# Layer norm, attention and feed-forward on eight cores: token tiles read in four pieces, first evictions shared between two engines, biases in one table of rows

**Profile.** One profiled execution on the slowest core, in us unless ns is written; L12 is line 12 of the kernel. 1 busy time (PEld: TensorE's weight loads), 2 busy tenths in 40 slices (PEclk: granted clock), 3 DMA queues, 4 the chain that ended last, 5 costly groups with the idle time before them and its releaser, 6 DMA issues.

```text
span 1004.6 us, 15925 instructions; the slowest of 8 cores (961.4 to 1004.6 us)
## 1 busy us (share of the span) xinstructions
PE 910.9 (91%) x6180; PEld 459.2 (46%) x6296; DVE 488.7 (49%) x657; ACT 229.4 (23%) x165; POOL 69.2 (7%) x88
## 2 busy tenths in 40 slices
PE   1598905999999999999999999999999989999997
PEld 1245402446656656666654434444444434444443
DVE  4538103064434343540005677677777767776421
ACT  1537200022222221010010022222222222222230
POOL 1000100000000000000001100000000000021124
PEclk9899956999999999999999999999999999999999
DMA  9999998459999999995359987576576599999999
GB/s 251 252 277 179 160 208 171 130 173 294 284 274 297 273 293 294 329 331 121 62 129 192 204 162 166 111 145 145 110 148 140 114 185 179 181 178 193 197 173 147
DMA packets 93945, 197.23 MB, mean 196 GB/s; under 512 B 40880, under 2 KB 57776, under 8 KB 77360
## 3 DMA queue, kind: packets, MB, share of 16 engines
q0 software_dynamic: 22720, 67.67, 43.7%
q1 hardware_dynamic: 25488, 103.03, 31.5%
q10 hardware_dynamic: 45664, 25.50, 9.2%
HBM read 214.03 MB, written 36.70 MB: 250 GB/s over the span
## 4 chain that ended last, share of the span: by engine, by line
PE 82%; another core or an unknown queue 6%; DMA 5%; DVE 2%; issue 2%; ACT 2%; ACTq 1%; DVEq 0%
PE pb L453 42%; PE sc L482 6%; PE pb L482 6%; PE pb L421 5%; PE sc L421 5%; DMA xt<-x_in 5%; PE pb L570 3%; PE pb L405 2%; PE sc L555 2%; PE sc L405 2%; PE sc L533 2%; PE sc L559 1%; PE pb L459 1%; PE pb L376 1%
## 5 line engine op out<-in xcount | busy, mean ns | idle before, releaser
L453 PE MATMUL pb<-xnT,w 128*128 128x512 bf16 x1964 | 457.6, 379 | 10.1 <-issue 8.3
L453 PEld LDWEIGHTS pb<-xnT,w 128*128 128x128 bf16 x2048 | 190.0, 98 | 221.1 <-issue 15.3
L742 ACT ACTIVATE ex<-sc 128x2048 bf16<-128x2048 f32 x64 | 120.1, 1877 | 338.6 <-PE sc L559 327.4
L910 DVE TENSOR_REDUCE mbuf<-sc 128x16 bf16<-128x2048 f32 x64 | 146.5, 2289 | 83.9 <-PE sc L533 83.9
L822 DVE TENSOR_TENSOR stage<-stage 128x1024 f32<-128x1024 f32 x64 | 78.3, 1226 | 137.6 <-DMA stage<-wq 137.6
L848 DVE SCALAR_TENSOR_TENSOR jb<-pb,fb_sb,jb 128x512 f32<-128x512 f32 x54 | 40.4, 747 | 99.8 <-PE pb L459 99.8
L482 PE MATMUL sc<-w,xnT 128*128 128x256 bf16 x512 | 76.9, 273 | 0.2 <-issue 0.2
L482 PE MATMUL pb<-w,xnT 128*128 128x256 bf16 x512 | 76.8, 273 | 0.0
L376 PE MATMUL pb<-w,xnT 128*128 128x512 bf16 x248 | 59.6, 400 | 10.9 <-ACT xnT L627 5.8
L405 PE MATMUL pb<-w,xnT 128*128 128x512 bf16 x126 | 30.0, 395 | 37.1 <-DVE qkev L764 37.0
L482 PEld LDWEIGHTS sc<-w,xnT 128*128 128x128 bf16 x512 | 49.4, 98 | 20.8 <-issue 3.3
(11 more groups left out here) (73 smaller groups left out, 597.0 us busy)
## 6 DMA issues: line engine op xcount, KB each, us to landing
stage<-wq SPq DMA_DIRECT2D x64, 1024.0 KB, 11.0
w<-wall POOLq DMA_DIRECT2D x48, 1024.0 KB, 12.9
out<-jb SPq DMA_DIRECT2D x54, 256.0 KB, 7.8
jb<-xr SPq DMA_DIRECT2D x51, 256.0 KB, 7.8
xt<-x_in SPq DMA_DIRECT2D x8, 1024.0 KB, 19.4
xt<-x_in ACTq DMA_DIRECT2D x8, 1024.0 KB, 25.2
out<-att POOLq DMA_DIRECT2D x5, 1024.0 KB, 19.6
out<-att POOLq DMA_DIRECT2D x8, 512.0 KB, 18.2
```

The source lines that it names most:

```text
L453: t.matmul(bank(6 + half), ring[slot][:, i * P:(i + 1) * P], xnT[:, i * TPC + half * 512:i * TPC + (half + 1) * 512], start=(i == 0), stop ...
L742: a.activation(ex[b % 2][:], sc[:], AF.Exp, scale=QSCALE).then_inc(s_exp, 1)
L910: v.reduce_max(mbuf[tile % 2][:].rearrange("p (g i u) -> p i g u", g=4, i=8)[:, n % 8], sc[:].rearrange("p (g u e) -> p g u e", g=4, u=4), ...
```

**Starting point.**

| | us |
|---|---|
| median of 3 runs, slowest core | 978.57 |
| lowest and highest run | 978.16, 1010.97 |
| profiled execution, span of its slowest core (core 0) | 1004.6 |
| spans of cores 1, 3, 5, 7 in it | 967.8, 961.4, 964.4, 964.9 |
| spans of cores 2, 4, 6 in it | 978.7, 979.2, 982.5 |
| TensorE busy on core 0 | 910.9 (91%) |
| VectorE, ScalarE, GpSimd busy on core 0 | 488.7, 229.4, 69.2 |

**Computes.**

```python
x = L0_attn_x                                   # (2, 4096, 4096) float32
xn = _layernorm(x, axis=-1)                     # eps 1e-5, no scale or shift
# attention: D = 128, 32 query heads, 8 key and value heads; softmax over HEADS, per token
q = jnp.einsum('bse,edh->bsdh', xn, Wq) + bq    # (.., 128, 32)
k = jnp.einsum('bse,edh->bsdh', xn, Wk) + bk    # (.., 128, 8)
v = jnp.einsum('bse,edh->bsdh', xn, Wv) + bv    # (.., 128, 8)
k = jnp.repeat(k, SCALE, axis=-1)
v = jnp.repeat(v, SCALE, axis=-1)
scores = jnp.einsum('bsdh,bseh->bsde', q, k) / np.float32(np.sqrt(D))
attn = jax.nn.softmax(scores, axis=-1)
out = jnp.einsum('bsde,bseh->bsdh', attn, v)    # reshaped to (.., 4096)
# feed-forward with adapters
y = jnp.einsum('bsd,od->bso', xn, weight) + bias
lo = jnp.einsum('bsr,bor->bso', jnp.einsum('bsd,brd->bsr', xn, A), Bw) * LORA_SCALE
x = x + out + y + jnp.where(use_lora, lo, jnp.zeros((), dtype=y.dtype))
```

**Change tried.** The token tiles are read in four pieces of 1024 columns, each with a semaphore of its own. Tiles 0 to 3 are issued by SyncE (pieces 0 and 2) and ScalarE (pieces 1 and 3), tiles 4 to 7 all by SyncE, tile 4 behind the landing of the third slab of weights. VectorE takes the moments of each piece as it lands. Normalization and transposes go by quarters of a tile. For tiles 0 to 3 VectorE evicts the first two banks of transposes and ScalarE the other two. TensorE transposes tiles 0 and 1 before the first keys, and tile 3 joins the tiles that are multiplied slab by slab. The key bias and the query biases come as rows of one table (48x1026), are split into three bf16 terms each by VectorE after tile 0, and are spread over the partitions by a matmul with ones; the key bias was a 128x1024 table before, and the query bias went by a sum on VectorE and a DRAM scratch. The small tables are joined into one.

```diff
+        def evicted(e, tt, k):
+
+            if tt < NDT and k < 2:
+                e.wait_ge(s_tvD, 2 * tt + k + 1)
+            elif tt < NDT:
+                e.wait_ge(s_tev, 2 * tt + k - 1)
+            else:
+                e.wait_ge(s_tev, 4 * tt + k + 1 - 2 * NDT)
+
+        def x_piece(e, tt, k):
+
+            e.dma_start(out=xt[tt % 3][:, 1024 * k:1024 * (k + 1)],
+                        in_=x_in[tt * P:(tt + 1) * P, 1024 * k:1024 * (k + 1)]).then_inc(s_xp[tt % 3][k], 16)
+
         block = ctx.enter_context(nc.Block())
 
 
         @block.sync
         def _(sy):
-            for tt in range(NT):
-                if tt >= 3:
-                    sy.wait_ge(s_nD, tt - 2)
-                sy.dma_start(out=xt[tt % 3][:, 0:2048],
-                             in_=x_in[tt * P:(tt + 1) * P, 0:2048]).then_inc(s_xl[tt % 3], 16)
+            for tt in range(4):
+                if tt == 3:
+                    sy.wait_ge(s_nD, 2)
+                    sy.wait_ge(s_nA, 2)
+                for k in (0, 2):
+                    x_piece(sy, tt, k)
+            for tt in range(4, NT):
+                if tt == 4:
+                    sy.wait_ge(s_w[2], 16)
+                sy.wait_ge(s_nD, 2 * (tt - 2))
+                sy.wait_ge(s_nA, 2 * (tt - 2))
+                for k in range(4):
+                    x_piece(sy, tt, k)
 
             for q in range(64):
                 if q == 0:
-                    sy.wait_ge(s_nD, 7)
-                    sy.wait_ge(s_nA, 7)
+                    sy.wait_ge(s_nD, 14)
+                    sy.wait_ge(s_nA, 14)
                 elif q == 2:
-                    sy.wait_ge(s_nD, 8)
-                    sy.wait_ge(s_nA, 8)
+                    sy.wait_ge(s_nD, 16)
+                    sy.wait_ge(s_nA, 16)
                 elif q >= 4:
                     sy.wait_ge(s_qsum, q - 3)
                 sy.dma_start(out=stage[q % 4][:], in_=wq_d[q]).then_inc(s_sg[q % 4], 16)
@@ -277,11 +291,12 @@
             g.dma_start(out=ident[:], in_=id_d).then_inc(s_id, 16)
             for s in range(4):
                 g.dma_start(out=ring[s][:], in_=wall[s]).then_inc(s_w[s], 16)
-            g.wait_ge(s_xl[0], 48)
-            g.wait_ge(s_xr[0], 48)
+            for k in range(4):
+                g.wait_ge(s_xp[0][k], 48)
             g.dma_start(out=ring[4][:], in_=wall[4]).then_inc(s_w[4], 16)
-            g.wait_ge(s_xl[1], 48)
-            g.wait_ge(s_xr[1], 48)
+            for k in range(4):
+                g.wait_ge(s_xp[1][k], 48)
+            g.wait_ge(s_bq3, 4)
             g.dma_start(out=ring[5][:], in_=wall[5]).then_inc(s_w[5], 16)
             for s in range(2, 4):
                 g.wait_ge(s_tr, 32)
...
@@ -353,11 +368,13 @@
         def _(t):
             t.wait_ge(s_id, 16)
             def transposes(tt):
-                t.wait_ge(s_nD, tt + 1)
-                t.wait_ge(s_nA, tt + 1)
                 for k in range(4):
+                    if k < 2:
+                        t.wait_ge(s_nD, 2 * tt + k + 1)
+                    else:
+                        t.wait_ge(s_nA, 2 * tt + k - 1)
                     if tt >= 1:
-                        t.wait_ge(s_tev, 4 * (tt - 1) + k + 1)
+                        evicted(t, tt - 1, k)
                     dst = bank(k).bitcast(BF16)
                     for c in range(8):
                         cc = 8 * k + c
@@ -368,7 +385,9 @@
 
                 if s == 0 and tt >= 4:
                     t.wait_ge(s_kqev, tt - 3)
-                t.wait_ge(s_tev, 4 * tt + s + 1)
+                evicted(t, tt, s)
+                if s == 0 and tt in (2, 3):
+                    t.wait_ge(s_kbc, 2)
                 if tt == 0:
                     t.wait_ge(s_w[s], 16)
                 for c in range(8):
@@ -381,13 +400,26 @@
                     mm.then_inc(s_pw, 1)
 
...
+            transposes(0)
+            transposes(1)
+            t.wait_ge(s_const, 1)
+            t.wait_ge(s_bq3, 4)
+            for b in range(2):
+                t.matmul(bank(6 + b), ones[32:35, :], bq3[32:35, b * 512:(b + 1) * 512],
+                         start=True, stop=True).then_inc(s_kb, 1)
+            first_keys(0, 0)
+            first_keys(1, 0)
+            transposes(2)
+            first_keys(2, 0)
             for tt in range(3):
-                transposes(tt)
-                first_keys(tt, 0)
-            for s in range(1, 4):
-                for tt in range(3):
+                first_keys(tt, 1)
+            transposes(3)
+            first_keys(3, 0)
+            first_keys(3, 1)
+            for s in range(2, 4):
+                for tt in range(4):
                     first_keys(tt, s)
-            for tt in range(3, NT):
+            for tt in range(4, NT):
                 transposes(tt)
                 for s in range(4):
                     first_keys(tt, s)
...
                 sb, k = q // 16, q % 16
                 if k == 0:
-                    t.wait_ge(s_bq3, 4)
                     for pr in range(4):
                         if sb == 0:
                             t.wait_ge(s_kqev, 11 + pr)
                         else:
                             t.wait_ge(s_qev, 4 * (sb - 1) + pr + 1)
-                        t.matmul(bank(QB + pr), ones[0:3, :],
-                                 bq3[0:3, sb * 256:(sb + 1) * 256].unsqueeze(1).broadcast_to([3, 2, 256]),
+                        t.matmul(bank(QB + pr), ones[0:12, :],
+                                 bq3[0:12, sb * 256:(sb + 1) * 256].unsqueeze(1).broadcast_to([12, 2, 256]),
                                  start=True, stop=False)
...
         @block.scalar
         def _(a):
             for tt in range(3):
-                a.dma_start(out=xt[tt][:, 2048:4096],
-                            in_=x_in[tt * P:(tt + 1) * P, 2048:4096]).then_inc(s_xr[tt], 16)
+                for k in (1, 3):
+                    x_piece(a, tt, k)
+                if tt == 0:
+                    a.dma_start(out=brows[0:48, :], in_=br_d).then_inc(s_br, 16)
...
                 if tt >= 2:
-                    a.wait_ge(s_nD, tt - 1)
+                    a.wait_ge(s_nD, 2 * (tt - 1))
                 a.activation(rst[tt % 2][:, 0:1], lnv[:], AF.Exp, scale=-0.5).then_inc(s_rstd, 1)
-                a.wait_ge(s_xr[tt % 3], 16 * (tt // 3 + 1))
                 a.wait_ge(s_nmr, tt + 1)
-                if tt >= 2:
-                    a.wait_ge(s_tr, 4 * (tt - 1))
-                a.activation(xn[tt % 2][:, 2048:4096], xt[tt % 3][:, 2048:4096], AF.Identity,
-                             bias=rst[tt % 2][:, 1:2], scale=rst[tt % 2][:, 0:1]).then_inc(s_nA, 1)
-                if tt + 3 < NT:
-                    a.wait_ge(s_nA, tt + 1)
-                    a.dma_start(out=xt[tt % 3][:, 2048:4096],
-                                in_=x_in[(tt + 3) * P:(tt + 4) * P, 2048:4096]).then_inc(s_xr[tt % 3], 16)
-                    if tt == 0:
-                        a.dma_start(out=bkb[:], in_=bk_d).then_inc(s_bk, 16)
-                        a.dma_start(out=cst[:], in_=cst_d).then_inc(s_small, 16)
-                        a.dma_start(out=bv[:], in_=bv_d).then_inc(s_small, 16)
-                        a.dma_start(out=bq[:], in_=bq_d).then_inc(s_small, 16)
-                        a.dma_start(out=fb[:], in_=fb_d).then_inc(s_small, 16)
-                        a.dma_start(out=lsi[:], in_=lsi_d).then_inc(s_small, 16)
-                        a.dma_start(out=bsel[:], in_=bsel_d).then_inc(s_small, 16)
-                for k in range(4):
+                for k in range(2, 4):
+                    a.wait_ge(s_xp[tt % 3][k], 16 * (tt // 3 + 1))
+                    if tt >= 2:
+                        a.wait_ge(s_tr, 4 * (tt - 2) + k + 1)
+                    a.activation(xn[tt % 2][:, 1024 * k:1024 * (k + 1)], xt[tt % 3][:, 1024 * k:1024 * (k + 1)],
+                                 AF.Identity, bias=rst[tt % 2][:, 1:2], scale=rst[tt % 2][:, 0:1]).then_inc(s_nA, 1)
+                if tt == 0:
+                    a.wait_ge(s_nA, 2)
+                    a.wait_ge(s_nD, 2)
+                    for k in (1, 3):
+                        x_piece(a, 3, k)
+                    a.dma_start(out=cst[:], in_=cst_d).then_inc(s_small, 16)
+                    a.dma_start(out=lsi[:], in_=lsi_d).then_inc(s_small, 16)
+                for k in range(2 if tt < NDT else 0, 4):
                     a.wait_ge(s_tr, 4 * tt + k + 1)
                     a.activation(xnT[:].rearrange("p (c t) -> p c t", t=TPC)[:, 8 * k:8 * k + 8, tt * P:(tt + 1) * P],
                                  bank(k).bitcast(BF16).rearrange("p (c t) -> p c t", t=P),
                                  AF.Copy).then_inc(s_tev, 1)
-                if tt == 5:
-                    a.wait_ge(s_bqs, 1)
-                    a.dma_start(out=scr_b.rearrange("j d -> d j"), in_=bqs[:],
-                                allow_slow_non_contiguous=True).then_inc(s_bqst, 16)
+                if tt == 1:
+                    for b in range(2):
```

(125 more changed lines are left out.)

**Predicted.** Transfers were taken to set the first 123 us, TensorE the limit from 200 us. Saving 8.5 us at best, set against a possibly late tile 4, was taken as 6.5 us and passed to the end: 972 us, 962 to 980.

**Effect.** The edit cost 4.5% of the run time.

| | before | after |
|---|---|---|
| median, slowest core, us | 978.58 (4 runs) | 1026.13 (4 runs, 1025.44 to 1027.48) |
| spans of the 8 cores in the profiled execution, us | 961.4 to 1004.6 | 1004.7 to 1025.6 |
| mean granted clock of the cores | 0.976 to 0.994 | 0.945 to 0.958 |

The ratio is 1.0453, 95% interval 1.0409 to 1.0497: slower by 47.6 us.

What follows compares the result with a forecast made beforehand.

Steps and rivals of the forecast that it cites:

- that pieces change nothing in the order of landing: First 123 us: transfers set the tiles' landing, and reading in pieces removes hardly any bytes; no delay of the first tiles was counted.
- the sum of bytes: Start of the kernel: five tiles and four weights, 18 MiB, are in when tile 4's right half lands at 73.84 us, 256 GB/s.
- tile 4 would come late behind the weights: Tile 4, sharing transfers with the fourth weights: if those land only at 74, tile 4 starts at 81 and the end is 116.
- that TensorE has no new wait at tile 4: Tile 4's transposes: start at 78 us instead of 80.37, following its last piece, with no other wait counted.
- The 4 us: Tile 4: estimated time from its last piece landing to its first transpose, as moments overlap the landing.
- every tile at the full clock (8.8 us): Last four tiles of the first keys: 1.79 + 6.99 = 8.8 us each, ending at 113 to 114 us instead of 122.6.
- what is saved in front reaches the end one for one: Behind the first 123 us: TensorE is the limit from 200 us on, so time saved ahead of it should shorten the kernel equally.
- the 8.5 that were forecast at best: First half of the keys: ends at 113 to 114 us instead of 122.6, a gain of 8.5 us at best.
- the gain forecast was 6.5: Whole kernel: 6.5 us taken as the gain, between 8.5 at best and an end of the first keys at 116 us.
- The 3.4 us of idle time: TensorE between 75 and 100 us: 3.4 us idle, expected to go because SyncE issues tiles 5 and 6 early.
- Tiles 5 and 6 did land early: Tiles 5 and 6: issued early by SyncE, so the 3.4 us of TensorE idle time between 75 and 100 us go.
- The strongest way to the other side: Tile 4, held back behind the weights, lands 8 us late and the kernel ends at 986 us; chance of slower 0.02.

**Why the prediction was wrong.**

**The main cause.** With the change the kernel took 1026.1 us instead of 978.6, and the larger part of that is TensorE's clock. On all eight cores it was granted 0.81 of full speed, between its two levels of 1.2 and 2.4 GHz, for some 160 us of work (104 to 264 us on core 4). A group of 32 matmuls took 8.40 us instead of 6.91, so 160 us held the work of 132: 28 us lost. What TensorE did before it: it paused at 50 to 60 us, ran, paused again at 89 to 94 us, and ran on. Each pause was taken away by itself, by reading the tiles in halves again or by moving the key biases of tiles 0 and 1 behind the normalization of tile 4:

| pauses | kernel | us | ratio |
|---|---|---|---|
| none | halves, key biases late | 978.08 | 0.9956 |
| second | halves | 985.9 | 1.0037 |
| first | key biases late | 991.01 | 1.0144 |
| both | the kernel after | 1026.13 | 1.0453 |
| first, and a second from idle work on VectorE | key biases late, 24 unused moments | 1025.66 | |

Added up, the two pauses would give 0.9956 + 0.0081 + 0.0188 = 1.0225; measured is 1.0453. The remaining 2.3%, 22 us, is more than the uncertainty of the ratios (0.3 to 0.6% each). It came only with both, and no core showed the 0.81 in the one profiled execution of each kernel with fewer pauses. So it is shown that the loss by the clock goes when either pause is taken away, and comes back when the second is made by other means (24 moments of VectorE ahead of tile 4's own, which nothing uses).

It is not shown that a core needs both. Cores 6 and 7 of the kernel after fell to 0.81 at 65 to 70 us, behind the first pause and ahead of the second, and so did cores 4 and 5 of the kernel with the idle work. Nor are the pauses enough: when the kernel was run again, cores 2 and 3 had both pauses and kept 1.00, and core 2 ended at 976.2 us, core 6 at 1024.0; and when the kernel before read its tiles in pieces, TensorE of all cores stood from 31 to 50 us and no core fell to 0.81 behind it. In one execution of the kernel before, of 1006.83 us and without a profile, cores 2 and 3 had mean clocks of 0.957 and 0.952, as low as in the kernel after. The pauses make the fall frequent; what decides it in a given execution is open.

The Trainium skill, TensorE: Matmul & The Clock Gate, under Seeing it yourself, tells of a current limiter that takes a die to 13/16 of the clock when a third core of it runs dense matmuls, and holds it while the load lasts. The level agrees with the trace (13/16 is 0.81). The condition does not: before the change eight cores ran densely at 1.00, and after it the clock came back at 264 us under the same load. It also fell by pairs of cores and not by dies.

**Account of core 4 after against core 2 before** (1025.6 and 978.7 us, 46.9 apart). The second half of the keys begins at 137.0 us instead of 122.6, 14.4 later. Of that 13.8 is the later start of tile 4 (94.14 instead of 80.37 us). The clock adds some 5 on the last three tiles (10.5 instead of 8.8 us each), and about as much falls away with the idle time that core 2 had ahead of tile 6. From 137 to 264 us the clock costs 127 x (1 - 6.91 / 8.40) = 22.5. At the start of the attention core 4 waits 14.0 us instead of 6.0:

```profile
PE sc L586 <- DVE mbuf L942: 8.4, 1, 8.4
PE sc L564 <- DMA qpl<-scr_q: 5.6, 1, 5.6
```

That is 8.0, and the three make 44.9 of 46.9.

**The step that failed first: that pieces change nothing in the order of landing.** The prediction took the landing of the tiles as set by the sum of bytes, and feared only that tile 4 would come late behind the weights. The opposite happened: the first tiles were late, and tile 4 was whole at 67.4 us instead of 73.8. In pieces of 1024 columns a packet of a token tile carries 3.6 KB instead of 7.2, with the packet counts of the queues still near one another, so weights took more of the bandwidth (the first land at 23.4 instead of 27.9 us) and the tiles less (tile 1 whole at 36 us instead of 21). With the halves put back alone, the packets are those of before and the kernel took 985.9 us. The Trainium skill, DMA: Bandwidth & Descriptors, under Queues, rings and completion order, says that an engine goes round-robin between its queues packet by packet. The near equal packet counts (491, 574 and 598 from 5 to 35 us) agree. Whether the row's size or the doubled number of transfers counts was not separated. The sum of bytes was off as well: it took 2 MiB for each slab of weights, and the trace counts 1 MiB. Five tiles and four slabs are then 14 MiB; the rest of the 18.8 MB moved by 74 us was mostly parts of tiles 5 and 6.

**The step that failed next: that TensorE has no new wait at tile 4.** The prediction had its transposes start at 78 us, 4 us behind the last piece; they started at 94.14, the largest miss in its sum. The 4 us were right: tile 2's last piece is there at 54.8 us and its transposes begin at 58.82. But the tile was not what was waited for. VectorE works in program order, and its key biases of tiles 0 and 1 stand ahead of the moments of tile 4. With tile 3 in the group of the first tiles these keys are complete at 84 to 86 us instead of 66 to 68 (core 1 before). VectorE idled for 12.14 us while tile 4 lay ready, and the transposes began at 94.14. With the key biases moved behind that normalization, the pause went and the kernel took 991.01 us.

**The term that was missing: the clock.** The prediction's sum takes every tile at the full clock (8.8 us) and has no term for a lower one. Measured are 10.5 us for a tile and 28 us over the whole stretch.

**The step that would have failed anyway: what is saved in front reaches the end one for one.** With the halves put back and the key biases moved, the first keys of core 2 end at 111.0 us, 11.6 us ahead of before, more than the 8.5 that were forecast at best. The core still ends at 978.2 us against 978.7, because TensorE then waits 15.4 us instead of 6.0 for the first queries. Cores that do not wait there pass on what they save, but they had only some 2 to 5 us to save: the first keys of cores 1, 3 and 7 ended at 112.2 to 114.7 us before, not at 122.6 as on core 2, from which the prediction argued. The ratio of 0.9956, 4 us, is what the rest of the change brings: the gain forecast was 6.5. The 3.4 us of idle time that the prediction read between 75 and 100 us also lie elsewhere than it says: 2.93 of them are ahead of tile 4.

**What held.** Tiles 5 and 6 did land early. The strongest way to the other side was put at 986 us, for a tile 4 that is held back by its landing; the loss by a lower clock was not among the ways considered.

**What to carry to other kernels.**

Cutting a transfer into pieces can also cut its share against every other queue that moves data at the time (here from 77% to 62% of the bytes): compare packets and bytes by queue before and after, and the landing of what now comes later. When work is regrouped on one engine, walk through the program of every other engine and look for an instruction that waits for the end of the group and stands ahead of one that could run. Compare granted clocks over long stretches in which an engine is fully busy: a second pause of 5 us on all cores cost 35 us here.

**What was not expected of the hardware.**

A granted clock of 0.81 lasted about 160 us and then ended under unchanged load (core 4: 104 to 264 us; cores 6 and 7, which began near 65 to 70 us, ended near 230 us). It came and stayed away in pairs of cores: 6 and 7 began together, 2 and 3 kept 1.00 together when the kernel was run again, and 4 and 5 began together, at 66 to 70 us, in the kernel with the idle work.

An engine can be held by the transfers it issues. In the kernel before with its tiles read in pieces, ScalarE stood 7.40, 10.35 and 8.72 us in the issues of three tables of 0.5 to 16 KB, where the three tables just ahead of them took 0.46 to 0.85 us each. That a full queue was the reason is likely, and not shown.

A small store to DRAM took 15.7 us to land on one core of the kernel before and 67.9 us on another in the same execution. The engine that waited for it held back all stores behind it, and this is the stall of some 50 us that made core 0 the longest there.
